# Two norm-attention-feed-forward layers on eight cores: 128 rows instead of 34 in the matmul that spreads the routing weights

### Which function is being tuned?

```python
logits = x2 @ gate_w.T
probs = jax.nn.softmax(logits, axis=-1)
top_w, top_i = jax.lax.top_k(probs, TOPK)
top_w = top_w / jnp.sum(top_w, axis=-1, keepdims=True)
wfull = jnp.sum(jax.nn.one_hot(top_i, E, dtype=x2.dtype) * top_w[..., None], axis=1)
gu = jnp.einsum('th,eih->tei', x2, w1)
g, u = (gu[..., :I], gu[..., I:])
act = jax.nn.silu(g) * u
down = jnp.einsum('tei,ehi->teh', act, w2)
routed = jnp.einsum('te,teh->th', wfull, down)
sgu = x2 @ sh_gu_w.T
sg, su = (sgu[..., :SHI], sgu[..., SHI:])
shared = jax.nn.silu(sg) * su @ sh_down_w.T
return hid + (routed + shared).reshape(b, s, h)
```

### Which lines change?

The contraction of `weigh` runs over 128 rows: `expert_of` and its source in DRAM get 94 more rows, all zero; `route_parts` gets 128 columns, set to zero by a memset ahead of the chain of routing steps, of which the first 34 are written as before; the transposes into PSUM, the copy to `routeT` and GpSimd's copies of `expert_of` cover 128 partitions. The count that ScalarE's Exp waits for rises by one, for the memset.

```diff
--- before.py
+++ after.py
@@ -881,7 +881,7 @@
         added = sem("added")
         if experts:
             added_hid = sem("added_hid")
-            expert_of = sb("expert_of", [2 * SELROWS, 2, P], F32R)
+            expert_of = sb("expert_of", [P, 2, P], F32R)
             gate_w, earlier = K.gate_w, K.earlier
             logit, expo, weight = (sb(n, [P, TT, E]) for n in ("logit", "expo", "weight"))
             greater, not_less = (sb(n, [P, TT, E, E]) for n in ("greater", "not_less"))
@@ -889,8 +889,8 @@
             top, total, inv = (sb(n, [P, TT]) for n in ("top", "total", "inv"))
             route = sb("route", [P, TT, SELROWS])
             route_high = sb("route_high", [P, TT, SELROWS], F32R)
-            route_parts = sb("route_parts", [P, TT, 2, SELROWS])
-            routeT = sb("routeT", [2 * SELROWS, T], F32R)
+            route_parts = sb("route_parts", [P, TT, P])
+            routeT = sb("routeT", [P, T], F32R)
             logits, exps, routed, turned, routeT_ready = (sem(n) for n in ("logits", "exps", "routed", "turned", "routeT_ready"))
             expert_ready = tally("expert_ready")
             chain = sem("chain")
@@ -965,7 +965,7 @@
             if experts:
                 pe.wait_ge(routed, 1)
                 for t in range(TT):
-                    mm = nc.tensor.transpose(ps_w[1][0:2 * SELROWS, t * P:(t + 1) * P], route_parts[:, t].rearrange("p two e -> p (two e)"), K.mats[:, EYE, :])
+                    mm = nc.tensor.transpose(ps_w[1][:, t * P:(t + 1) * P], route_parts[:, t], K.mats[:, EYE, :])
                 mm.then_inc(turned, 1)
                 pe.wait_ge(routeT_ready, 1)
                 weigh(0)
@@ -1010,7 +1010,7 @@
             for j in range(UP_SLOTS):
                 split_up(j)
             if experts:
-                act.wait_ge(chain, 2)
+                act.wait_ge(chain, 3)
                 nc.scalar.activation(expo[:], expo[:], ACT.Exp).then_inc(exps, 1)
             for j in range(AHEAD_BLOCKS):
                 take(j)
@@ -1019,7 +1019,7 @@
                 for j in range(UP_SLOTS):
                     split_down(j)
                 act.wait_ge(turned, 1)
-                nc.scalar.activation(routeT[:], ps_w[1][0:2 * SELROWS, :], ACT.Copy).then_inc(routeT_ready, 1)
+                nc.scalar.activation(routeT[:], ps_w[1][:], ACT.Copy).then_inc(routeT_ready, 1)
             for j in range(blocks):
                 if experts:
                     act.wait_ge(*weighed.at(j))
@@ -1085,6 +1085,7 @@
                     ins.then_inc(chain, 1)
                     dve.wait_ge(chain, steps[0])
 
+                link(nc.vector.memset(route_parts[:], 0.0))
                 dve.wait_ge(logits, 1)
                 all_logits = ps_w[0][:, 0:TT * E].rearrange("p (t e) -> p t e", e=E)
                 link(nc.vector.tensor_reduce(top[:], all_logits, AXX, ALU.max))
@@ -1106,8 +1107,8 @@
 
                 link(nc.vector.tensor_copy(route_high[:], route[:]))
                 high = route_high[:].bitcast(F32)
-                link(nc.vector.tensor_copy(route_parts[:, :, 0, :], high))
-                nc.vector.tensor_tensor(route_parts[:, :, 1, :], route[:], high, ALU.subtract).then_inc(routed, 1)
+                link(nc.vector.tensor_copy(route_parts[:, :, 0:SELROWS], high))
+                nc.vector.tensor_tensor(route_parts[:, :, SELROWS:2 * SELROWS], route[:], high, ALU.subtract).then_inc(routed, 1)
 
             def make(j):
                 if j < blocks:
@@ -2059,7 +2060,7 @@
                 HID = sb("HID", [P, KC, T], until_delta)
                 experts = Hidden(nc, until_delta, "moe", J0, dram["ff0_up"], dram["ff0_down"])
                 K.gate_w, K.earlier = sb("gate_w", [P, KC, E], until_delta), sb("earlier", [P, E, E], until_delta)
-                K.expert_rows = sb("expert_rows", [2 * SELROWS, J0, P], until_delta)
+                K.expert_rows = sb("expert_rows", [P, J0, P], until_delta)
 
                 def load_experts(eng, i):
 
@@ -2114,9 +2115,9 @@
 
     ch = np.arange(J0 * P)
     expert_of = (np.minimum(ch // I, E)[None, :] == np.arange(SELROWS)[:, None]).astype(np.float32)
-    expert_of = np.concatenate([expert_of, expert_of])
+    expert_of = np.concatenate([expert_of, expert_of, np.zeros((P - 2 * SELROWS, J0 * P), np.float32)])
     earlier = np.broadcast_to(np.tri(E, k=-1, dtype=np.float32), (P, E, E))
-    return {"earlier": earlier, "mats": mats, "level_mask": level_mask, "expert_of": expert_of.reshape(2 * SELROWS, J0, P)}
+    return {"earlier": earlier, "mats": mats, "level_mask": level_mask, "expert_of": expert_of.reshape(P, J0, P)}
 
 
 def constants_of_half(second):
```

### What did one profiled run look like?

The page is one execution under the profiler, slowest core; times in us unless marked ns, Lnnn a source line. Parts: engine busy times, 40 slices in busy tenths (PEclk is TensorE's granted clock), DMA queues, the critical chain, the costliest instruction groups (busy, mean ns, idle before and its releaser), DMA issues. The chain is left out here.

```text
span 1011.7 us, 16414 instructions; the slowest of 8 cores (1006.4 to 1011.7 us)
## 1 busy us (share of the span) xinstructions
PE 881.1 (87%) x4919; PEld 692.3 (68%) x4919; DVE 593.8 (59%) x1302; ACT 562.8 (56%) x1262; POOL 522.7 (52%) x765
## 2 busy tenths in 40 slices
PE   4955999999967999975689999999999999989767
PEld 2412777777745677753478888888888888879556
DVE  3263355544544444456678879787888879765211
ACT  2743444444424555545767685867767686845332
POOL 0201344443312566632488868787777868786000
PEclk8967999999996999998799999999999999999759
DMA  6000244411002000004210000101010011000000
GB/s 180 28 1 11 75 167 172 136 42 42 22 1 75 0 1 1 1 0 124 100 49 22 32 18 22 59 22 59 22 59 22 13 47 32 2 12 2 1 0 11
DMA packets 16746, 42.70 MB, mean 42 GB/s; under 512 B 4066, under 2 KB 7266, under 8 KB 15730
## 3 DMA queue, kind: packets, MB, share of 16 engines
q1 hardware_dynamic: 16660, 41.65, 12.8%
HBM read 41.35 MB, written 0.29 MB: 41 GB/s over the span
## 5 line engine op out<-in xcount | busy, mean ns | idle before, releaser
L1973 POOL TENSOR_TENSOR dl_kq<-dl_kq,dl_dec 128x256 f32<-128x256 f32 x112 | 81.6, 729 | 70.0 <-PE dl_k L1445 70.0
L1445 PE MATMUL dl_k<-dl_kq,dl_ks 128*128 128x128 f32 (+1 forms) x896 | 110.2, 275 | 2.9 <-POOL dl_ks L1976 2.0
L1445 PEld LDWEIGHTS dl_k<-dl_kq,dl_ks 128*128 128x128 f32 x896 | 106.1, 191 | 4.8 <-issue 2.7
L1410 PE MATMUL dl_a<-XN_part,dl_w_part 128*128 128x512 f32 (+2 forms) x384 | 84.0, 357 | 8.5 <-DVE dl_yq L1780 5.1
L756 POOL TENSOR_TENSOR att_prob<-att_prob,att_inv 128x128 f32<-128x128 f32 (+1 forms) x64 | 46.1, 720 | 75.8 <-DVE att_inv L780 74.2
L1976 POOL TENSOR_TENSOR dl_ks<-dl_ks,dl_dec 128x256 f32<-128x256 f32 x112 | 80.8, 722 | 0.0
L1687 ACT ACTIVATE dl_z<-dl_t 64x128 f32<-64x128 f32 x192 | 51.9, 271 | 36.3 <-PE dl_t L1471 32.7
L1410 PEld LDWEIGHTS dl_a<-XN_part,dl_w_part 128*128 128x128 f32 x384 | 59.5, 193 | 18.4 <-DVE dl_yq L1780 7.1
L568 PE MATMUL att_lin<-XN_part,att_qk_part 128*128 128x512 f32 x192 | 60.8, 455 | 10.1 <-ACT att_qk_part L661 10.1
L1859 DVE TENSOR_TENSOR dl_tm<-dl_tm,dl_t 128x256 f32<-128x256 f32 x112 | 46.0, 415 | 37.6 <-PE dl_t L1480 36.4
L1045 POOL TENSOR_TENSOR moe_up_part<-moe_up,moe_up_part 128x512 fp32r<-128x512 f32 x25 | 31.9, 1280 | 67.1 <-ACT moe_up_part L993 67.1
(11 more groups left out here) (275 smaller groups left out, 2361.8 us busy)
## 6 DMA issues: line engine op xcount, KB each, us to landing
dw_proj<-in_delta_w SPq DMA_DIRECT2D x8, 1152.0 KB, 6.8
att_w<-in_attn_w SPq DMA_DIRECT2D x16, 512.0 KB, 4.7
moe_up<-in_ff_up SPq DMA_DIRECT2D x5, 1024.0 KB, 7.3
dl_beta<-beta_rows SPq DMA_DIRECT2D x16, 256.0 KB, 3.6
moe_down<-in_ff_down SPq DMA_DIRECT2D x5, 512.0 KB, 8.5
dw_out<-in_delta_w SPq DMA_DIRECT2D x8, 256.0 KB, 6.6
moe_up<-in_ff_up SPq DMA_DIRECT2D x1, 1280.0 KB, 9.3
memory_w<-in_l0w SPq DMA_DIRECT2D x1, 1024.0 KB, 10.4
```

The costliest lines, as they stand in the source:

```text
L1410: mm = nc.tensor.matmul(out[:, 0:width], w_parts[w][:, b, (KC * m + c) * P:(KC * m + c + 1) * P], rhs(x, c), start=n == 0, stop=n == len(p ...
L1445: mm = nc.tensor.matmul(bank_k[b][:, c * CH:c * CH + reads * HALF], ks[p][:, at], second, start=True, stop=True)
L1973: nc.gpsimd.tensor_tensor(halves_of(keys, 1), halves_of(keys, 1), bcast(d[:, :, 0], 2, half), ALU.mult).then_inc(b_kd.sem, 1)
```

### What were the times without the change?

| | us |
|---|---|
| median of 3 runs (1013.01, 1013.41, 1024.74) | 1013.41 |
| the profiled execution, its own time | 1013.63 |
| its span on the slowest core | 1011.7 |
| spans of the 8 cores | 1006.4 to 1011.7 |
| TensorE busy, slowest core | 881.1 (87%) |
| VectorE / ScalarE / GpSimd busy | 593.8 / 562.8 / 522.7 |
| weigh matmuls (25), first and last start | 334.6 and 441.9 |

### What was expected?

The prediction took TensorE to bound the experts' loop; 0.65 us less a block over twenty intervals made 13 us at most, taken as 12 us, so 1001.5 us was forecast, range 998.5 to 1011.

### What happened to the run time?

New time over old: 0.9935, so faster.

The changed kernel takes 1005.55 us (median of 20 executions, 1004.55 to 1059.87) against 1013.35 us for the kernel before: ratio over the runs 0.9935 with a 95% interval of 0.9907 to 0.9963. In a second series the same kernel took 1005.67 us against 1013.45 us, ratio 0.9919, interval 0.9902 to 0.9935. So the change makes the kernel 7.8 us (0.8%) faster by the medians, and moves it by less than 2%.

A forecast was written before the change was run, and what follows sets the result against it.

The forecast's parts named there:

- What bounds the stage: Experts' loop, 380 to 404 us: TensorE bounds the kernel, busy 24.00 us of 24.00; GpSimd 15.89 us.
- The cause: Weight loads around the 34-row load: idle 0.36 and 0.25 us, from a switch of the number of rows.
- The size: A block of the experts' loop: 1.27 + 1.40 + 1.27 + 0.21 = 4.15 us instead of 4.80, 0.65 us less.
- The 1 us taken off for semaphores: Experts' loop: 13 us at most, taken as 12 us, since some of the gap may belong to the semaphores.
- What was taken to be free: GpSimd copies stay 0.80 us each; memset runs while VectorE waits; 1,600 KB load issued at 98 us, needed near 315.
- The last blocks of the loop: End of the experts' loop: the last four blocks wait for VectorE and gain nothing.
- The strongest way to the other side: Gaps at the 34-row load come from semaphore waits; nothing saved, larger load and memset make it 1014 us.

### Why was the prediction right on the cause and too high in the size?

**What bounds the stage.** It was said that TensorE alone sets the pace of the experts' loop, where a block is 19 matmuls: six each for gate, up and down projection, and one that spreads the routing weights. So it was: after the change TensorE is still busy for all 24.00 us from 380 to 404 us, GpSimd, the next, for 17.92.

**The cause.** The claim was that the idle time of the weight loads on both sides of the 34-row load comes from a switch of the number of rows and not the semaphores, and the runs bear it out. This is the main cause of the 7.8 us: the matmul that spreads the routing weights stood on 34 rows between matmuls on 128, and each change between the two cost TensorE 0.2 us. The first weight load behind a change did not run under the matmul before it: the 34-row load and its matmul both started at 384.36 us, while with 128 rows the load started 0.22 us ahead of its matmul. With only this matmul put back on 34 rows, and all else of the change kept, the kernel took 1012.9 us and the block 4.80 us instead of 4.41. With 64 rows it was 4.81 us, with 65 rows 4.42 us and the kernel 1005.9 us. Two 34-row matmuls side by side made the block 5.03 us, the same two apart, with four changes instead of two, 5.44 us. The Trainium skill, page "TensorEngine Tiling (Array Packing)", section "Key Properties", states that changing the tiling mode drains TensorE, and its section "When to Use Tiling" takes a contraction of 64 rows or fewer as row tiling; by this rule, the runs agree, with 0.2 us as the price of a change here and a border between 64 and 65 rows.

**The size: the step that failed.** A block was to fall by 0.65 us, from 4.80 to 4.15, and fell by 0.39, to 4.41. The term that was mis-sized is the time of one matmul in the stream. It was read as 0.21 us from the distance between the first loads of the gate (moe_g) and the up projection (moe_u) before the change (1.26 us for six). But the first load of moe_g came late there: it stood behind the switch and hid under nothing, so that this distance left out part of a matmul. The next distance, moe_u to the down projection (moe_o), was free of the switch and already 1.40 us, and the sum took it as it was and the others at 0.21 us a matmul. After the change the distance from moe_g to moe_u is 385.45 - 384.06 = 1.39 us, as the other two are (1.40 and 1.39), or 0.23 us a matmul; 19 x 0.232 = 4.41 us. What the two distances at the switch lost (1.71 to 1.39, 0.43 to 0.23, together 0.52 us) the distance behind it gave back in part (0.13 us). Over 20 intervals of the loop 0.39 us make 7.8 us; the 25 spreading matmuls gained 8.1 us from first to last, and the kernel 7.8 us; 12 us were forecast, with 1001.5 us as the time. The 1 us taken off for semaphores (13 to 12) went the right way for a reason that the runs don't bear out. The range, 998.5 to 1011 us, held the 1005.55 because it was wide towards a smaller gain.

**What was taken to be free.** The copies of 128 instead of 34 partitions on GpSimd took 803 ns instead of 802, the larger load landed over 200 us before its use, and the memset of 0.48 us lay inside VectorE's wait. That was right. The last blocks of the loop, which wait for VectorE, were taken to gain nothing, and gained nothing: the last two intervals between spreading matmuls took 4.77 us together before and 4.78 us after.

**The strongest way to the other side**, that the semaphore waits make the gaps and the kernel takes 1014 us, did not come: with the same waits, 34 rows have the gaps and 65 rows don't.

**What stays open.** After the wait for the routing weights, some cores ran part of the first blocks at the lower clock (granted clock 0.66 to 0.80 in the lowest mean of 5 us, 1.00 on the other cores) and lost 1.5 us: 5 of 8 cores in the trace of before, none of 8 and then 2 of 8 in the two of the change. With all runs together it was 25 of 40 cores where the spreading matmul had 34 or 64 rows, and 5 of 24 where it had 65 or 128; but with 64 rows and with 65, all else the same, it was 3 of 8 each time. This may be a second, smaller benefit or the timing of the cores; the runs don't settle it.

### What carries over to other kernels?

Look in the timeline of the weight loads for short idle times at which nothing was awaited, on both sides of a matmul whose contraction is smaller than that of its neighbours: TensorE's busy share doesn't show them, as it was 24.00 us of 24.00 with and without. Where a matmul of 34 or 64 rows stands alone between matmuls of 128, zero rows up to 65 or more remove two changes of 0.2 us each, here for no time on the copies (fewer than 34 rows weren't tried); where there are several of the same kind, put them side by side (5.03 us a block against 5.44 apart). And take the time of one matmul from a stretch whose loads are all hidden, not from the group right behind a gap.

### What did the runs show that was not expected?

- The border lies between 64 and 65 rows: 4.81 us a block with 64, 4.42 with 65.
- A matmul of 512 columns in a stream of hidden loads took 0.23 us at a granted clock of 1.00 (2.4 GHz), on 128 rows as on 34 (a second 34-row matmul side by side with the first added 5.03 - 4.80 us), and a block took 4.42 us with 65 rows in one of them and 4.41 with 128.
- Right after TensorE had stood idle for 2.4 us, its granted clock fell on 5 of 8 cores of the kernel before (on one of them 0.74 in the mean of 5 us, so for a part of them at the lower level of 1.2 GHz) and rose again, at a price of 1.5 us (107.2 instead of 105.7 us for the loop).
